# A one-core ViT block with routed experts: the last loop body reordered, first expert rows turned earlier, final sums cut in two

## The chip, the cores and the metric

The kernel runs on one core of one Trainium2 chip. The metric is the device time of one execution in microseconds (us), as the median of several runs. Engines are called PE (TensorE), DVE (VectorE), ACT (ScalarE), POOL (GpSimd) and SP (SyncE).

## The reference

```python
h = patches @ W.T + b + pos            # 64 images of 96x96, 36 patches of 768 each, 256 channels
h = concat([cls_tok, h])               # 37 tokens per image, 2368 in all
h = h + attention(layernorm(h))        # 16 heads of 16, causal, then Wo
h = h + ffn(layernorm(h))

# ffn on all tokens, x = layernorm(h):
scores = sigmoid(x @ gate_w.T); s = scores + gate_bias            # 16 experts in 4 groups
keep the 2 groups with the greatest max of s; choose 4 experts by s in them
y = sum over the 4 chosen e of scores[e] * (silu(x @ w1[e].T) * (x @ w3[e].T)) @ w2[e].T
z = (silu(x @ ws1.T) * (x @ ws3.T)) @ ws2.T                       # shared expert
ffn = y + z                                                       # everything float32
```

## The kernel before

**Groups of images.** The 64 images are done in 8 groups (ITERS) of 8 images, 296 tokens (three tiles of 128, 128 and 40 rows). A loop body b overlaps three stages: patches and projections of group b+1, attention of group b, and back end (output product, second norm, gate, routing, scatter of rows) of group b-1. Each engine has its own order of this work, written out by hand in its `body` and, for group 7's attention with group 6's back end, in its `last_body`. Semaphores tie the engines together, and each engine's queue runs strictly in order.

**Attention.** It goes in units u of two images (28 to 31 in the last body). PE: `scores(u)`. DVE: `off_max(u)` takes off the row maximum. ACT: `exponentials(u)`. DVE: `sums_of(u)` gives the reciprocal sums. POOL: `normalize`. PE: `probabilities(u)` turns them, ACT copies them, PE: `attend(u)`, ACT and DVE: `attended(u)` write the result as a high and a low part. `heads_apart` (DVE and POOL) spreads the keys for a unit. `project` is the output product Wo, `residual` adds it and takes the moments on DVE, `norm` (POOL) makes scale and shift, `norm2` (ACT) applies them, `turn2`/`turned2` turn the result for the gate, `logits` (PE) and `gate` (ACT) give the scores.

**Routing.** DVE picks groups and experts in `groups_kept` and `experts_chosen`; PE counts in `rank`; DVE finds a place for each token and expert in `pages_needed` and `places`, which end with `dest`. POOL then sends the group's normed rows to these places in DRAM, `to_pages`: 12 indirect DMAs of up to 128 rows for each group, one group later than the attention. A page holds 128 rows of one expert; there are 89 pages. `find_full`, `full_pages`, `find_places`, `order` and `find_order` find the 24 pages that are full after group 5, so that these can be worked off first.

**Expert steps.** After the bodies come 54 steps (STEPS) of two blocks of 128 rows each, 19 blocks of the shared expert and 89 pages: blocks 0 to 7 are shared, 8 to 15 are pages 0 to 7, 16 to 23 shared, 24 to 39 pages 8 to 23, then the pages from 24 on, then 3 shared. Step k: PE `up(k)`, `turn_rows(k+2)`, `turn_gated(k-1)`, `down(k-2)`; ACT `silu(k)`, `high(k+2)`, `gated_high(k-1)`, `weighted(k-2)`; DVE `gated(k)`, `low(k+2)`, `gated_low(k-1)`, `shared_result`. Each float32 product is three products of high and low parts. `turn_rows` turns the rows of a block, `high` and `low` split them. Group 7's back end runs inside the first steps at TURN2_AT, LOGITS_AT, ROUTE_AT and RANK_AT, and so does the rest of group 6's routing. `facts_of` (DVE) reads expert and token numbers of eight pages, when these have landed.

**POOL and SP in the steps.** POOL runs `scatter(q)` for each page, in order, which sends the weighted result of page q to `expert_rows`; group 6's `to_pages` stand ahead of scatter 0, group 7's 12 between scatter 7 and scatter 8. SP loads the blocks into a ring of 16; it loads block 40 and later only when all scatters of `to_pages` have landed.

**Final sums.** For each of 19 tiles of 128 tokens, SP loads the four expert results (`expert_rows(s)`), DVE adds them and the shared result in three adds (`add_up`), PE turns the sum (`sum_up`), ACT copies it, SP stores it. This happens from step 34 on, at ADD_AT[s], and for the last tiles after the steps.

```python
DONE_AT = [max(n, FULL + E) for n in FIRST]
    ADD_AT.append(max(filled // 2 + 7, ADD_AT[-1] + 1 + s % 2 if s else 0))
```

## Time and profile before

| | us |
|---|---|
| median of 3 runs | 542.11 (541.06 to 543.73) |
| profiled execution, its own time | 542.73 |
| its span, first to last instruction | 540.8 |
| PE busy in the span | 467.5 (86%) |
| DVE busy | 381.2 (70%) |
| POOL busy | 296.9 (55%) |
| ACT busy | 251.9 (47%) |
| mean granted clock of PE | 0.897 |

The span is 1.9 us shorter than the execution's own time. The profile gives times from the start of the span; the bodies run to about 333, the expert steps from there to about 525. The granted clock is a share of full speed: 1.00 is 2.4 GHz, 0.50 is 1.2 GHz.

### The profile page before, as it was taken

To read this page: it belongs to the slowest core of one execution; us is meant where nothing else is said; L and a number is where in the kernel's file an instruction comes from. 1 tells how busy PE (TensorE), PEld (TensorE's weight loads), DVE (VectorE), ACT (ScalarE), POOL (GpSimd) and SP (SyncE) were. 2 spreads that over 40 slices of the span, in tenths; PEclk is the share of its full clock that TensorE was granted. 3 is DMA by queue.
4 is the path that set the end of the run, shared out by engine and by line. 5 is a ranking of instruction groups with operands and counts; after the bars stand their busy time and mean duration, and the time that the engine had idled before them with its cause. 6 is when DMAs were issued, how large, how long until landed. Compare 5 with 4: busy or idle time off the path is not lost.

```text
span 540.8 us, 13603 instructions
## 1 busy us (share of the span) xinstructions
PE 467.5 (86%) x4464; PEld 405.2 (75%) x4464; DVE 381.2 (70%) x1061; ACT 251.9 (47%) x575; POOL 296.9 (55%) x340
## 2 busy tenths in 40 slices
PE   2698899997998998998989786788995999999982
PEld 1486786875977977878859575688995999888871
DVE  2525558978788797888887857657752556777765
ACT  0432445433444534443443342454562777666651
POOL 0412435267567577676676682253674667655560
PEclk9978899997897997997998856797997999999995
DMA  9480705218137045153164154553437767998554
GB/s 311 118 277 27 221 12 171 86 51 273 40 85 259 28 135 203 57 174 134 59 207 138 38 172 108 159 172 89 144 103 212 209 190 228 308 294 268 182 157 150
DMA packets 57843, 84.50 MB, mean 156 GB/s; under 512 B 8299, under 2 KB 47087, under 8 KB 57648
## 3 DMA queue, kind: packets, MB, share of 16 engines
q1 hardware_dynamic: 47840, 62.69, 38.4%
q0 software_dynamic: 8368, 20.03, 10.3%
q10 hardware_dynamic: 1568, 0.91, 0.6%
q8 instruction: 39, 0.64, 0.5%
q14 instruction: 28, 0.23, 0.2%
HBM read 43.92 MB, written 41.64 MB: 158 GB/s over the span
## 4 chain that ended last, share of the span: by engine, by line
PE 61%; DVE 17%; issue 7%; POOL 6%; DMA 4%; ACT 3%; SPq 1%; DVEq 0%; POOLq 0%; ACTq 0%
PE mid L1346 11%; PE mid L1329 8%; PE mid L1331 7%; PE mid L1330 7%; PE ps_s L1329 4%; PE ps_pt L1413 3%; PE ps_o L1427 3%; PE ps_s L1331 3%; PE ps_s L1330 3%; PE ps_pt L1574 3%; POOL expert_pages L551 2%; PE ps_s L1402 2%; DVE fr L1233 2%; DMA arena<-in_xT_dram 2%; PE mid L1446 1%
## 5 line engine op out<-in xcount | busy, mean ns | idle before, releaser
L619 POOL DMA_INDIRECT expert_rows<-arena x89 | 88.2, 991 | 62.4 <-ACT arena L840 45.2
L551 POOL DMA_INDIRECT expert_pages<-arena,dest x96 | 94.6, 986 | 39.0 <-issue 27.0
L1346 PE MATMUL mid<-wp_s,arena 128*128 128x256 f32 (+1 forms) x288 | 69.6, 400 | 10.6 <-DMA arena<-in_xT_dram 10.6
L1346 PEld LDWEIGHTS mid<-wp_s,arena 128*128 128x128 f32 (+1 forms) x288 | 49.4, 176 | 28.6 <-issue 14.9
L1329 PE MATMUL ps_s<-wexp_h,fr 128*128 (+1 forms) x216 | 65.4, 303 | 5.6 <-DVE fr L1233 4.3
L1331 PE MATMUL ps_s<-wexp_h,fr 128*128 (+1 forms) x216 | 62.2, 288 | 0.0
L1330 PE MATMUL ps_s<-wexp_l,fr 128*128 (+1 forms) x216 | 62.1, 287 | 0.0
L1329 PE MATMUL mid<-w_h,fr 128*37 128x256 f32 (+2 forms) x176 | 54.5, 310 | 1.6 <-DVE fr L951 0.7
L515 POOL TENSOR_TENSOR arena<-arena,rinv 101x592 f32<-101x592 f32 x32 | 38.6, 1216 | 30.7 <-DVE rinv L945 30.4
L1239 DVE TENSOR_TENSOR arena<-arena,ps_s 128x256 f32<-128x256 f32 x54 | 22.6, 418 | 44.5 <-ACT arena L822 43.0
L1330 PE MATMUL mid<-w_l,fr 128*37 128x256 f32 (+2 forms) x176 | 52.5, 298 | 0.0
L1331 PE MATMUL mid<-w_h,fr 128*37 128x256 f32 (+2 forms) x176 | 52.3, 297 | 0.0
L1329 PEld LDWEIGHTS ps_s<-wexp_h,fr 128*128 128x128 f32 x216 | 42.5, 197 | 9.7 <-issue 8.3
L507 POOL TENSOR_TENSOR arena<-arena,qmask_s 128x296 f32<-128x296 f32 x32 | 24.5, 771 | 43.2 <-PE ps_s L1402 27.1
L822 ACT ACTIVATE arena<-ps_s 128x256 f32<-128x256 f32 x54 | 20.8, 384 | 51.7 <-PE ps_s L1331 44.8
L1233 DVE TENSOR_TENSOR fr<-ps_pt,fr 128x512 fp32r<-128x512 f32 x54 | 37.1, 689 | 10.0 <-ACT fr L815 9.6
L1330 PEld LDWEIGHTS ps_s<-wexp_l,fr 128*128 128x128 f32 x216 | 42.6, 197 | 0.0
L1331 PEld LDWEIGHTS ps_s<-wexp_h,fr 128*128 128x128 f32 x216 | 42.4, 196 | 0.0
L670 ACT ACTIVATE arena<-arena 101x592 f32<-101x592 f32 x32 | 22.8, 711 | 39.1 <-DVE arena L937 39.1
L840 ACT ACTIVATE arena<-mid,arena 128x256 f32<-128x256 f32 x89 | 37.5, 471 | 5.4 <-PE mid L1331 3.3
L815 ACT ACTIVATE fr<-ps_pt 128x512 fp32r<-128x512 f32 x54 | 32.2, 598 | 11.2 <-PE ps_pt L1574 9.1
L655 ACT ACTIVATE arena<-mid 128x296 f32<-128x296 f32 x32 | 13.3, 416 | 49.0 <-PE mid L1331 49.0
(176 smaller groups left out, 1243.3 us busy)
## 6 DMA issues: line engine op xcount, KB each, us to landing
arena<-expert_pages SPq DMA_DIRECT2D x89, 136.0 KB, 3.0
arena<-expert_rows SPq DMA_DIRECT2D x18, 512.0 KB, 4.2
expert_pages<-zero_s SPq DMA_DIRECT2D x6, 1224.0 KB, 9.8
arena<-in_wexp_dram SPq DMA_DIRECT2D x17, 384.0 KB
arena<-in_xT_dram SPq DMA_DIRECT2D x7, 888.0 KB, 6.0
arena<-normed_rows SPq DMA_DIRECT2D x18, 128.0 KB, 2.4
out_dram<-arena SPq DMA_DIRECT2D x18, 128.0 KB, 4.2
residual_rows<-arena SPq DMA_DIRECT2D x16, 128.0 KB, 2.1
```

The costliest lines, as they stand in the source:

```text
L507: pool.tensor_tensor(bdk[:, u % 2, 1].rearrange("p m (h k) -> p m h k", h=HQ), kT[:, 1, 2 * p:2 * p + 2, None, :].to_broadcast([P, 2, HQ, N]),
L515: pool.tensor_tensor(probs(u), probs(u), rinv[0:SPAN, u % 2, :, None].to_broadcast([SPAN, HEADS, N]), ALU.mult).then_inc(S["s_norm"], 1)
L551: pool.indirect_dma_start(out=pages, out_offset=bass.IndirectOffsetOnAxis(ap=dest[0:ROWS[t], i % 2, t, k:k + 1], axis=0), in_=xrow[0:ROWS[ ...
L619: pool.indirect_dma_start(out=yk, out_offset=bass.IndirectOffsetOnAxis(ap=homes_i[:, q:q + 1], axis=0), in_=ystage[:, q % YRING], in_offse ...
L670: act.activation(probs(u), probs(u), ACT.Exp).then_inc(S["s_exp"], 1)
L815: act.activation(x_h[:, k % 2].rearrange("p m c t -> p (m c t)"), ps_pt[:, 512 * (k % 2):512 * (k % 2) + 512], ACT.Copy).then_inc(S["xh_ok ...
L840: act.activation(ystage[:, q % YRING], mid[1 + k % 2][:, D * (m % 2):D * (m % 2) + D], ACT.Copy, scale=facts[:, q, 0:1]).then_inc(S["ye_ok ...
L1233: dve.tensor_tensor(x_l[:, k % 2].rearrange("p m c t -> p (m c t)"), ps_pt[:, 512 * (k % 2):512 * (k % 2) + 512], x_h[:, k % 2].rearrange( ...
L1329: pe.matmul(o, stat_h, mov_h, start=first, stop=False)
L1330: pe.matmul(o, stat_h, mov_l, start=False, stop=False)
L1331: return pe.matmul(o, stat_l, mov_h, start=False, stop=last)
L1346: m = pe.matmul(bank("patch", i, t)[0:ROWS[t], 0:D], x_s[:, c, tile(t)], wp_s[:, c], start=(c == 0), stop=(c == PC - 1))
```

## The change

- In all four `last_body` orders the four attentions come one after the other. On PE, group 6's turns come behind `probabilities(31)` and `full_pages` behind `attend(31)`; `logits(6)` and `order()` come behind the last body, ahead of group 7's `project`. POOL spreads `normalize` between and ahead of group 5's scatters; six of these come last. DVE does `residual(6, t)` one by one; `groups_kept(6)` and `experts_chosen(6)` move into steps 0 and 1, `pages_needed(6)` and `places(6)` from step 0 to 2, and PE's `rank(6)` to step 2. DVE's `split_experts` of the last expert now stands ahead of `attended(31)`.
- `turn_rows(0)`, `high(0)` and `low(0)` stand ahead of group 7's output product, `turn_rows(1)` right behind it. For this the buffers x_h, x_l, g_h and g_l are laid out anew, so that the ones of step 0 don't lie over what the product reads.
- The waits for the two PSUM banks of `down` move from ahead of the steps into `down(0)` and `down(1)`.
- Group 7's back end inside the steps comes one step later.
- `add_up` is cut: `pairs_added(s)` (the first add) stays in step ADD_AT[s], the other two come in the next step behind `gated`. PE's `sum_up` and ACT's `turned_sum` come one step later, and one tile more is summed behind the steps.

```diff
-TURN2_AT, LOGITS_AT, ROUTE_AT, RANK_AT = 2, 3, 4, 6
+TURN2_AT, LOGITS_AT, ROUTE_AT, RANK_AT = 3, 4, 5, 7
-LATE = sum(at <= STEPS for at in ADD_AT)
+LATE = sum(at <= STEPS - 1 for at in ADD_AT)
...
@@ gpsimd, last_body @@
                 heads_apart(b, 1)
-                to_pages(c - 1, 0, 1, 2)
+                to_pages(c - 1, 0, 1)
+                heads_apart(b, 2)
                 normalize(b, 0)
-                heads_apart(b, 2)
                 heads_apart(b, 3)
+                to_pages(c - 1, 2)
                 normalize(b, 1)
+                to_pages(c - 1, 3, 4)
+                normalize(b, 2)
+                to_pages(c - 1, 5)
                 norm(c, 1, "h2", "x2_ok")
+                normalize(b, 3)
                 result_places(c)
-                to_pages(c - 1, 3, 4, 5)
-                normalize(b, 2)
-                to_pages(c - 1, 6, 7, 8)
-                normalize(b, 3)
-                to_pages(c - 1, 9, 10, 11)
+                to_pages(c - 1, 6, 7, 8, 9, 10, 11)
@@ scalar, last_body @@
                 exponentials(u + 2)
+                probabilities(u + 1)
+                attended(u + 1)
+                exponentials(u + 3)
+                probabilities(u + 2)
+                attended(u + 2)
                 for t in range(TILES):
                     norm2(c, t)
-                probabilities(u + 1)
-                exponentials(u + 3)
-                attended(u + 1)
+                probabilities(u + 3)
                 turned2(c, 0)
                 turned2(c, 1)
-                probabilities(u + 2)
-                attended(u + 2)
+                attended(u + 3)
+                act.wait_ge(S["v_ps"], PAIRS * ITERS)
+                act.wait_ge(S["qk_ps"], 4 * ITERS)
+                high(0)
                 gate(c)
                 split_expert(NE - 1)
-                probabilities(u + 3)
-                attended(u + 3)
@@ vector, last_body @@
+                heads_apart(b, 1)
                 off_max(u)
-                heads_apart(b, 1)
+                heads_apart(b, 2)
+                sums_of(u)
+                off_max(u + 1)
                 residual(c, 0)
-                sums_of(u)
-                heads_apart(b, 2)
-                off_max(u + 1)
-                residual(c, 1)
-                residual(c, 2)
                 sums_of(u + 1)
                 heads_apart(b, 3)
                 off_max(u + 2)
+                residual(c, 1)
                 attended(u)
                 sums_of(u + 2)
                 off_max(u + 3)
+                residual(c, 2)
                 attended(u + 1)
+                sums_of(u + 3)
                 find_full()
-                sums_of(u + 3)
                 attended(u + 2)
-                groups_kept(c)
-                find_places()
                 split_experts(range(2 * ITERS, NE))
                 attended(u + 3)
-                experts_chosen(c)
+                find_places()
+                low(0)
                 find_order()
@@ vector, steps @@
                 if k < STEPS:
                     gated(k)
+                for s in in_step(k - 1, range(LATE)):
+                    add_up(s)
...
                 if k == 0:
+                    groups_kept(ITERS - 2)
+                if k == 1:
+                    experts_chosen(ITERS - 2)
+                if k == 2:
                     pages_needed(ITERS - 2)
                     places(ITERS - 2)
...
                 for s in in_step(k, range(LATE)):
-                    add_up(s)
+                    pairs_added(s)
@@ tensor, last_body and behind it @@
                 attend(u + 1)
+                probabilities(u + 2)
+                attend(u + 2)
+                probabilities(u + 3)
                 for t in range(TILES):
                     turn2(c, t)
-                probabilities(u + 2)
-                logits(c)
-                attend(u + 2)
+                attend(u + 3)
                 full_pages()
-                probabilities(u + 3)
-                order()
-                attend(u + 3)
...
+            pe.wait_ge(S["pt_ok"], PAIRS * ITERS)
+            turn_rows(0)
+            logits(ITERS - 2)
+            order()
             for t in range(TILES):
                 project(ITERS - 1, t)
+            turn_rows(1)
             pe.wait_ge(S["s_sub"], PAIRS * ITERS)
-            pe.wait_ge(S["pt_ok"], PAIRS * ITERS)
             pe.wait_ge(S["o_ok"], PAIRS * ITERS)
-            for b in range(1, 3):
-                name, n = read_by(max((use for use, (on, _) in uses.items() if on == b), key=turns.index))
-                pe.wait_ge(S[name], n)
-            turn_rows(0)
-            turn_rows(1)
-            rank(ITERS - 2)
@@ tensor, steps @@
+                if k == TURN2_AT - 1:
+                    rank(ITERS - 2)
...
-                for s in in_step(k - 1, range(LATE)):
+                for s in in_step(k - 2, range(LATE)):
                     sum_up(s)
```

## Rows read from the trace of the kernel before

**Rows 1.** Windows: us, busy time of each engine, granted clock, DMA share, GB/s.
```profile
299.30:333.00 33.70, 24.59 (x285) 20.16 (x285) 24.90 (x80) 10.04 (x21) 20.36 (x23) 0.60 0.34 104
...
460.00:525.00 65.00, 60.26 (x488) 56.57 (x487) 48.25 (x118) 43.82 (x111) 39.40 (x40) 1.00 0.77 244
```

**Rows 2.** TensorE's waits, 299.3 to 333: total, times, longest (us).
```profile
PE mid L1533 <- DVE arena L1167: 2.9, 1, 2.9
```

**Rows 3.** Timeline of the last body: start us, us, engine and line.
```profile
312.21 1.58 ACT L704 ACTIVATE arena<-arena,shift,rstd 128x256 f32<-128x256 f32 x3 [0.78 <-POOL shift L533]
...
315.00 2.60 SPq L383 DMA_DIRECT2D arena<-normed_rows  x4
...
321.00 1.21 POOL L515 TENSOR_TENSOR arena<-arena,rinv 101x592 f32<-101x592 f32 x1
...
322.36 1.66 PE L1413 MATMUL ps_pt<-id_s,arena 101*101 101x101 f32 x8
...
327.13 0.98 PE L1427 MATMUL ps_o<-arena 101*32 101x37 f32 x32
...
328.86 0.58 PE L1329 MATMUL mid<-w_h,fr 128*128 128x256 f32 x1 [0.74 <-DVE fr L951]
```

**Rows 4.** Timeline: group 7's first and last scatter of 12, DVE and PE after them.
```profile
384.88 0.96 POOL L551 DMA_INDIRECT expert_pages<-arena,dest  x1 [0.30 <-issue]
...
398.72 0.91 POOL L551 DMA_INDIRECT expert_pages<-arena,dest  x1 [0.30 <-issue]
...
412.11 0.19 DVE L1255 TENSOR_TENSOR arena<-arena 128x32 f32<-128x32 f32 x1 [8.21 <-DMA arena<-expert_pages]
...
414.55 0.66 PE L1601 MATMUL ps_o<-id_s,arena 128*128 128x128 f32 x2 [4.87 <-DVE fr L1243]
```

**Rows 5.** Groups by line, 299.3 to 333: busy us, mean ns.
```profile
L1446 PE MATMUL mid<-gate_s,arena 128*128 128x16 f32 x12 | 2.6, 366 | 0.0
...
L641 ACT ACTIVATE wexp_h<-arena 128x768 fp32r<-128x768 f32 x1 | 0.8, 846 | 0.0
```

**Rows 6.** Timeline of DVE: first and last of each routing part; the expert split.
```profile
322.99 0.40 DVE L957 TENSOR_SCALAR lg<-lg 128x48 f32<-128x48 f32 x1
...
325.45 0.17 DVE L979 TENSOR_SCALAR kneg<-grank 128x12 f32<-128x12 f32 x1
...
326.80 0.95 DVE L1074 TENSOR_TENSOR wexp_l<-arena,wexp_h 128x768 fp32r<-128x768 f32 x1
...
328.72 0.20 DVE L984 TENSOR_TENSOR sm<-biased,kneg 128x48 f32<-128x48 f32 x1
...
331.34 0.16 DVE L1012 TENSOR_SCALAR arena<-topi 128x12 f32<-128x12 uint32 x1
...
341.94 0.17 DVE L1022 TENSOR_TENSOR count<-mid,count 128x16 f32<-128x16 f32 x1
...
345.98 0.17 DVE L1068 CAST dest<-arena 128x12 int32<-128x12 f32 x1
```

**Rows 7.** Timeline: first up product, DVE's first and last of steps 1 and 2.
```profile
336.98 0.55 PE L1329 MATMUL ps_s<-wexp_h,fr 128*128 128x256 f32 x1 [0.63 <-DVE fr L1233]
...
346.07 0.41 DVE L1239 TENSOR_TENSOR arena<-arena,ps_s 128x256 f32<-128x256 f32 x1
...
349.54 0.75 DVE L1277 TENSOR_TENSOR arena<-mid,arena 128x256 f32<-128x256 f32 x2
```

**Rows 8.** Group 6's first scatter; durations (ns, min/median/max) of all 96.
```profile
347.05 1.10 POOL L551 DMA_INDIRECT expert_pages<-arena,dest  x1 [9.98 <-DVE dest L1068]
...
L551 POOL DMA_INDIRECT expert_pages<-arena,dest x96: 903/960/1719, 113.1 to 398.7; - x96
```

**Rows 9.** Timeline around one sum, and TensorE's waits from 455 to 526.
```profile
462.64 0.38 PE L1640 MATMUL mid<-id_s,arena 128*128 128x128 f32 x2
463.78 0.38 PE L1329 MATMUL ps_s<-wexp_h,fr 128*128 x1 [0.76 <-DVE fr L1233]
...
PE ps_s L1329 <- DVE fr L1233: 3.7, 8, 0.8
```

More of the change, by code:

```diff
@@ L248, in build @@
             turns += [("patch", a, t) for t in range(TILES) if front_on]
-            turns += [("turn2", c, n) for n in range(2) if back_on] + [("lg", c, 0)] * back_on
-            turns += [("full", c, 0), ("order", c, 0)] * (b == ITERS - 1)
+            turns += [("turn2", c, n) for n in range(2) if back_on] + [("full", c, 0)] * (b == ITERS - 1)
+            turns += [("lg", c, 0)] * back_on + [("order", c, 0)] * (b == ITERS - 1)
             turns += [("turn1", a, n) for n in range(2) if front_on] + [("qk", a, n) for n in range(2) if front_on]
@@ L780, in body, with high @@
                     values(a, 3)
+            def high(k):
+                act.wait_ge(S["tr_ps"], k + 1)
+                if k >= 2:
+                    act.wait_ge(S["up_ps"], k - 1)
+                act.activation(x_h[k % 2].rearrange("p m c t -> p (m c t)"), ps_pt[:, 512 * (k % 2):512 * (k % 2) + 512],
+                               ACT.Copy).then_inc(S["xh_ok"], 1)
             def last_body():
@@ L850, in _ @@
             act.wait_ge(S["wo_ps"], TILES * ITERS)
-            high(0)
             high(1)
@@ L1294, in _ @@
             dve.wait_ge(S["wo_ps"], TILES * ITERS)
-            low(0)
             low(1)
@@ L1605, in down @@
                 pe.wait_ge(S["gl_ok"], k + 1)
-                if k >= 2:
+                if k < 2:
+                    name, n = read_by(max((use for use, (on, _) in uses.items() if on == 1 + k), key=turns.index))
+                    pe.wait_ge(S[name], n)
+                else:
                     shared = shared_before(2 * (k - 1))
@@ L1660, in _ @@
                     rank(ITERS - 1)
-                for s in in_step(k - 1, range(LATE)):
+                for s in in_step(k - 2, range(LATE)):
                     sum_up(s)
```

39 lines of the change are left out of this document (18 added, 21 removed).

## The prediction

> **What bounds the kernel now.** I read the windows of the stretches first, then the chain that ended last, PE's waits in each stretch, and the timelines around the places where the chain leaves PE. Through the first seven bodies the chain stays on PE, and the change doesn't touch them. It touches three stretches.
>
> The first is the last body, 299.3 to 333. PE is busy for 24.6 of 33.7 us, at a mean granted clock of 0.60, so it mostly waits and runs at its lower level (1.2 GHz) [rows 1]. The reader should see its worst wait: order() stands in PE's queue ahead of the fourth attend and waits 2.9 us for DVE [rows 2], and attend(31), the output products of image group 7 and the first expert rows all stand behind it [rows 3].
>
> The second is what the expert steps wait for in their middle. POOL issues 12 scatters of group 7's tokens from 384.88 to 399.63, behind the scatter of page 7. SP may load pages from number 24 on only when they have landed. DVE then sits idle for 8.21 us until 412.11 and TensorE stalls with it [rows 4]. So from step 17 on all times are set by when POOL starts those 12 scatters, and PE's own lead in the steps before is worth nothing beyond that.
>
> The third is 460 to 525, with PE busy for 60.3 of 65.0 us at full clock [rows 1]. The chain reaches the end through it and then through a tail (last page scatter, load of the sums, store) which the change leaves at its length.
>
> **The last body, step by step.** I lay the new queues over the old durations. u counts pairs of images, 28 to 31 here.
> - DVE does heads_apart(1) and (2) while it waits anyway, and takes the residuals of group 6 one at a time between the softmax steps in place of two together. POOL no longer has three scatters ahead of normalize 28 and two triples ahead of 30 and 31. Each scatter takes 0.96 and 0.30 of issue [rows 4, 8]. Laid out in order: sums for u=28 are ready at 303.4, u=29 at 307.05, u=30 at 311.45, u=31 at 315.6. The norm of group 6 on POOL stands ahead of normalize(31), and it ends at 316.35, so normalize(31) starts at 316.4. Before, it started at 321.00 [rows 3]. The same 12 scatters of group 5 still end at about 325.7, as six of them now come last.
> - probabilities(31) takes 1.7 [rows 3] from 317.65, the three turns 1.5, attend(31) 1.0, so attend(31) ends at 321.8. Before, it ended at 328.1 [rows 3]. That is 6.3 us gained.
> - It is given back at once. DVE's split_experts(16) now stands ahead of attended(31), and waits for ACT's split_expert(16), which stands behind gate(6), behind logits(6), behind turn_rows(0). turn_rows(0) waits for the first shared rows: SP issues these about 2.2 us after the first norm2, as before (312.21 to 315.00 [rows 3]). norm2 moves to 316.6, so the issue is at 319.35, and the second block lands at about 322.4. From there: turns 0.8 to 323.2; logits 2.6 at the low clock [rows 5] to 325.85; gate 0.25; ACT's split 0.85 [rows 5] to 327.0; DVE's split 0.95 [rows 5] to 328.0; attended 0.3; find_places 1.2 (325.62 to 326.80 in the rows, the end of L979 to the start of L1074 [rows 5, 6]) to 329.55; order 0.3. project(7) starts at 329.85, which is 1.0 **later** than before (328.86 [rows 3]).
> - From project to the first up product took 8.1 us (328.86 to 336.98 [rows 3, 7]), with PE waiting for the residuals and then for high(0) and low(0). Now these two are done, and DVE's work on the residuals doesn't hold up the turn of block 1: project 3.95, turn_rows(1) 0.8, so up(0) starts at 334.6, a gain of 2.4.
>
> **Steps 0 to 4.** Before, DVE did the routing of group 6 mostly in the body: groups 2.6 us (322.99 to 325.62), experts 2.8 (328.72 to 331.50), and pages and places 4.2 (341.94 to 346.15) in step 0 [rows 6]. Now all 9.6 us stand in steps 0, 1 and 2. up(0) ends at 336 (full clock) to 337.2 (half). With silu, gated, high and low DVE comes to groups_kept at about 338.1 (339.2 at half clock). Then 2.6 + 4.2 for its own work in steps 1 and 2 (346.07 to 350.29 before [rows 7]) + 2.8 + 4.2 give 352.0 to 353.1; I take 352.6 for the end of places(6), against 346.15. PE waits about 2.6 us at turn_gated(3) for it. turn2(7) and logits(7) come one step later, so up(5) starts at 356.4 to 357.3 in my layout, 1 to 2 us earlier than in the timeline before. The cover of this DVE work is the time in each step in which DVE waits for PE; where it is used up, as here, PE waits.
>
> **Steps 5 to 9 and POOL.** The order of places(7) and page 7 turns around. Before, places(7) (step 7) held up gated(8) and gated_low(7), and so down(7), the weighting of page 7 and its scatter, right ahead of 384.88. Now places(7) is in step 8, behind gated_low(7). A step of PE takes 2.9 us at full clock (60.26 us for the 21 steps 34 to 54 [rows 1]). From up(5) at 356.4 this gives up(6) at 359.3 and up(7) at 362.1; PE then waits 1.9 in step 7 for gated_low(5) and for chosen, so up(8) comes at 367.6, up(9) at 370.6, down(7) ends at 373.7 and page 7 is weighted at 374.6. If PE falls to the low level over some 7 us of this, as it ran in the last body, it is 378. POOL now comes later to it: group 6's 12 scatters start at 352.6 + 0.9 = 353.5 (dest to the first issue, 346.15 to 347.05 [rows 6, 8]), one each 1.27 us, so until 368.6, then eight page scatters at 1.29, to 378.9. The 12 scatters of group 7 could start at 379.0 where POOL bounds, at 380.6 where PE does with the lower clock. Against 384.88 that is 5.9 and 4.3; the layout leaves out small stalls, and PE waits enough in steps 2 to 4 to lose its clock, so I take **4.3**. DVE's facts wait carries it to the end one for one, because PE and DVE have 4.9 and 8.2 us of slack there [rows 4]. The bounds: 0, if page 7 is no earlier than now, and 5.9.
>
> **Sums in two pieces.** sum_up(s) on PE waits at the end of a step for add_up(s), and the loads of the next step's expert numbers stand behind it in the same queue. The rows show it: the sum's turns at 462.64, the next up at 463.78 after 0.76 idle, a wait of this kind 8 times for 3.7 us in all [rows 9]. Now sum_up comes one step later, with its data ready, and the wait goes. What is late next: the release of y_in comes a step (3 us) later too, so SP loads expert_rows later, with page loads behind them; these have a lead of several steps. DVE's two last adds move ahead of low(k+2), which PE needs two steps later; DVE is busy for 48.3 us of these 65 [rows 1], so it has room to catch up. Bounds 0 and 4.7 (all idle time in 460 to 525 [rows 1]); I take **3.1**. The sixth-last sum moves from step 54 into the tail: three adds of DVE in time in which DVE waits for the last pages, so nothing.
>
> **A rule against it.** The 12 scatters of group 6 now run beside other DVE work than before, and one scatter of the 96 took 1.719 us against a median of 0.960 [rows 8]. The Trainium skill, SBUF — State Buffer, "Who interferes with whom", says that DVE and GpSimd share a port pair as an exclusive lock, and that a DVE instruction with two SBUF inputs blocks a GpSimd one that reads SBUF. By that rule the adds of routing and sums would stretch POOL's queue, which this change makes nearly critical; the trace hardly shows it, as the median scatter is within 0.06 of the shortest.
>
> **The sum.** 4.3 + 3.1 = 7.4 off the profiled execution: its span of 540.8 becomes 533.4, its time of 542.73 (1.9 around the span) 535.3. It stood 0.6 above the median of the three runs, 542.11, so **534.7** for the median.
>
> **The rivals.**
> - *Given back early (PE paces page 7).* DVE's 9.6 us in steps 0 to 2 and the cold clock leave page 7 only 1 to 2 us earlier. For it speaks that up(5) gains only 1 to 2. Against it, that places(7) now comes behind page 7. Time: 542.1 - 1.5 - 3.1 = 537.5.
> - *The sums' wait only moves* (to low(k+2), or to expert_rows which SP now loads later): 542.1 - 4.3 = 537.8. Together with the first: 540.6, no change.
> - *Everything holds and the clock stays up*: 5.9 + 4.4 = 10.3, so 531.8.
> - *Slower: POOL's queue becomes the bound.* 20 scatters stand between the end of places(6) and group 7's. The reserve is 5.9 us, 0.29 each. If they take the longest seen, 1.72 in place of 0.97, that is 15.0 us, so group 7's start comes 9.1 later than now; less 3.1 for the sums: 542.1 + 6.0 = 548.1. It decides for slower from 0.59 us more per scatter ((5.9 + 3.1 + 2.7) / 20). One scatter in 96 speaks for it, the median against it.
>
> **How the numbers follow.** Forecast as above 0.42; given back early 0.20; sums only move 0.13; both 0.08; everything holds 0.10; slower 0.07. The forecast's own range is 533 to 536.5. A range from 531.0 to 540.0 leaves out the slower case, most of "both", and a tail under 531. 0.5% is 2.7 us, about what a measurement of this kernel can tell from no change: faster means under 539.4, slower over 544.8. The chances of faster: 0.42 + 0.20 + 0.13 + 0.10, less a little for spread, and a little of "both": 0.83; same 0.10; slower 0.07.
>
> **What the profile after would show.** attend(31) ending near 322, DVE idle from 318 to 327 ahead of the expert split, order_ok near 330.7, up(0) near 334.6; places(6) ending at 352 to 353 and the first of group 7's scatters at 379 to 381; DVE's wait for the pages ending at 407 to 408; PE's waits behind sum_up gone, PE busy for over 98% there. The prediction is wrong if group 7's scatters start after 384, if places(6) ends after 356, or if a new wait for low or y_in stands in 460 to 525.

## The result and the profile after

The changed kernel took **530.69 us** (median of 4 runs, 527.23 to 535.65) against 542.29 us of the kernel before beside it (4 runs, 541.06 to 543.73), which is 0.979 of it. It is faster, as forecast, but 0.3 us below the forecast's range (531.0 to 540.0; forecast 534.7). Executions of either kernel differ by 7 to 11 us with the granted clock that they happened to get (0.90 in the mean at the low end, 0.93 at the high one), so most medians below mix the two, and every ratio, given with its 95% interval in brackets, takes only executions within 1.5% of the fastest of their kernel.

By that rule the ratio of this result is 0.971 [0.9657, 0.9764], and it is too good: it sets the changed kernel's three executions at 0.922 to 0.936 (528.18, 527.23 and a further one of 524.47) against a kernel before whose four took 541.06 to 543.73, as its later executions did at a clock of 0.901 or less. At the low end the changed kernel took 533.21, 535.65 and, in a further execution, 535.50: in the mean 534.8, which is 7.5 us less than 542.3. The two repetitions below give a ratio of 0.982 to 0.983.

The profiled execution after had a clock of 0.903 and took 533.21 us, with a span of 531.3. It is the one to lay beside the profile of before (clock 0.90, span 540.8, time 542.73). It is 9.5 us shorter, where the forecast for it was 7.4.

Windows of the changed kernel (us, busy time of each engine, granted clock, DMA share, GB/s), to lay beside [rows 1]:

```profile
299.30:333.00 33.70, 24.89 (x287) 21.23 (x280) 21.97 (x59) 10.51 (x21) 20.29 (x23) 0.65 0.38 117
460.00:515.00 55.00, 52.23 (x426) 49.53 (x424) 42.47 (x108) 38.59 (x97) 36.92 (x36) 1.00 0.78 242
```

The last body is no denser than before: PE is busy for 24.9 of 33.7 us again. Late in the steps PE is busy 95.0% of the time, against 92.7%; the forecast had over 98%.

Timeline of the changed kernel's last body, to lay beside [rows 3, 6, 7]. The columns are start, duration, engine, line, operation, and in brackets the idle time ahead of it and who ended it:

```profile
315.80 1.19 POOL L516 TENSOR_TENSOR arena<-arena,rinv 101x592 f32<-101x592 f32 x1
317.04 1.68 PE L1426 MATMUL ps_pt<-id_s,arena 101*101 101x101 f32 x8 [2.19 <-POOL arena L516]
318.64 1.79 SPq L384 DMA_DIRECT2D arena<-normed_rows  x4
319.87 0.98 PE L1440 MATMUL ps_o<-arena 101*32 101x37 f32 x32
321.05 1.09 PE L1585 MATMUL ps_pt<-id_s,arena 128*128 128x128 f32 x4
321.93 2.58 PE L1459 MATMUL mid<-gate_s,arena 128*128 128x16 f32 x12
324.65 0.83 ACT L643 ACTIVATE wexp_h<-arena 128x768 fp32r<-128x768 f32 x1
325.52 0.96 DVE L1078 TENSOR_TENSOR wexp_l<-arena,wexp_h 128x768 fp32r<-128x768 f32 x1 [7.81 <-ACT wexp_h L643]
327.90 0.26 PE L1546 MATMUL mid<-arena,ones_s 128*128 128x89 bf16 x1 [3.39 <-DVE arena L1171]
328.00 0.55 PE L1342 MATMUL mid<-w_h,fr 128*128 128x256 f32 x1
332.69 0.56 PE L1342 MATMUL ps_s<-wexp_h,fr 128*128 128x256 f32 x1
```

The fourth normalize moved from 321.00 to 315.80 and the fourth attend ended at 320.85 in place of 328.1. Then DVE stands still for 7.81 us ahead of split_experts(16), and project(7) starts only 0.86 us earlier than before, at 328.00. From there to the first up product it is 4.69 us in place of 8.1. The wait of PE ahead of order() that the change was to remove (2.9 us [rows 2]) stands there again, 3.39 us, now ahead of project(7).

POOL and DVE of the changed kernel through steps 2 to 17, to lay beside [rows 4, 8]. The two conversions to dest end places(6) and places(7); L621 is a page's scatter, L552 one of a group's twelve:

```profile
349.92 0.17 DVE L1072 CAST dest<-arena 128x12 int32<-128x12 f32 x1
375.27 0.17 DVE L1072 CAST dest<-arena 128x12 int32<-128x12 f32 x1
```
```profile
350.99 1.10 POOL L552 DMA_INDIRECT expert_pages<-arena,dest  x1 [15.57 <-DVE dest L1072]
...
366.17 1.07 POOL L621 DMA_INDIRECT expert_rows<-arena  x1 [0.30 <-issue]
...
371.82 0.98 POOL L621 DMA_INDIRECT expert_rows<-arena  x1 [0.71 <-ACT arena L845]
...
376.15 0.98 POOL L621 DMA_INDIRECT expert_rows<-arena  x1 [0.30 <-issue]
377.44 0.97 POOL L552 DMA_INDIRECT expert_pages<-arena,dest  x1 [0.30 <-issue]
...
391.27 0.91 POOL L552 DMA_INDIRECT expert_pages<-arena,dest  x1 [0.30 <-issue]
```
```profile
403.50 0.19 DVE L1258 TENSOR_TENSOR arena<-arena 128x32 f32<-128x32 f32 x1 [5.07 <-DMA arena<-expert_pages]
```
```profile
405.94 0.66 PE L1612 MATMUL ps_o<-id_s,arena 128*128 128x128 f32 x2 [3.49 <-DVE fr L1246]
```

places(6) ends 3.9 us **later** than before (350.09 against 346.15), and yet group 7's scatters start 7.4 us earlier (377.44 against 384.88). Between 366 and 377 POOL issues its scatters nearly back to back, idle 1.5 us for ScalarE's weighting in two places: TensorE's pace and POOL's queue bind at almost the same time. DVE's wait for the pages ends at 403.50 against 412.11.

PE's waits in the changed kernel, 460 to 515 (total, times, longest), to lay beside [rows 9]:

```profile
PE ps_o L1612 <- DVE fr L1246: 0.9, 1, 0.9
PE ps_s L1342 <- DVE fr L1183: 0.9, 2, 0.4
```

Of the 8 waits for DVE's low(k) [rows 9], 3.7 us in all, two are left, 0.9 us (L1183 is `low`, L1246 `gated_low`).

**The account.** I cut both spans at four rows: the last body's start (the end of places(5) on DVE, 298.92 and 298.43), the end of the facts wait (412.11 and 403.50), the last page scatter (526.41 and 515.23) and the span's end. The pieces differ by -0.49, -8.12, -2.57 and **+1.68**, in all -9.5. For the experiments I give the three last pieces, counted from the last body's start, because what lies ahead of it is the same code in every kernel and yet differs in length (the last section). The steps' piece runs from DVE's second instruction of facts_of, 0.2 us behind the wait's end.

### The profile page after: what moved, and what is told of

Same layout as the page of the kernel before. It is cut to its first block, busy times and chain, and to the rows that moved or that the text cites. A ratio compares the mean times of both kernels' runs of the same rounds, so it can differ in the third digit from the quotient of the medians.

```text
span 531.3 us, 13606 instructions
## 1 busy us (share of the span) xinstructions
PE 463.4 (87%) x4464; PEld 403.6 (76%) x4464; DVE 379.9 (72%) x1061; ACT 252.5 (48%) x575; POOL 299.0 (56%) x340
## 4 chain that ended last, share of the span: by engine, by line
PE 70%; DVE 12%; issue 5%; DMA 4%; POOL 4%; ACT 3%; SPq 1%; POOLq 0%; DVEq 0%; ACTq 0%
PE mid L1359 11%; PE mid L1342 9%; PE mid L1343 8%; PE mid L1344 8%; PE ps_s L1342 5%; PE ps_s L1344 4%; PE ps_s L1343 4%; PE ps_pt L1426 4%; PE ps_pt L1585 4%; PE ps_o L1440 3%; PE ps_s L1415 3%; PE ps_o L1612 2%; DMA arena<-in_xT_dram 2%; PE mid L1459 2%; DVE lg L961 1%
## 5 line engine op out<-in xcount | busy, mean ns | idle before, releaser
L552 POOL DMA_INDIRECT expert_pages<-arena,dest x96 | 94.7, 986 | 44.4 <-issue 26.5
L621 POOL DMA_INDIRECT expert_rows<-arena x89 | 90.4, 1015 | 45.3 <-ACT arena L845 27.6
L1183 DVE TENSOR_TENSOR fr<-ps_pt,fr 128x512 fp32r<-128x512 f32 x54 | 37.1, 688 | 8.0 <-ACT fr L788 7.8
```

Source lines behind the costliest of these rows:

```text
L552: pool.indirect_dma_start(out=pages, out_offset=bass.IndirectOffsetOnAxis(ap=dest[0:ROWS[t], i % 2, t, k:k + 1], axis=0), in_=xrow[0:ROWS[ ...
L621: pool.indirect_dma_start(out=yk, out_offset=bass.IndirectOffsetOnAxis(ap=homes_i[:, q:q + 1], axis=0), in_=ystage[:, q % YRING], in_offse ...
L1183: dve.tensor_tensor(x_l[k % 2].rearrange("p m c t -> p (m c t)"), ps_pt[:, 512 * (k % 2):512 * (k % 2) + 512], x_h[k % 2].rearrange("p m c ...
```

## The experiments

The theory after the result: (A) the end is set by POOL's start of group 7's twelve scatters; (B) what lets them start early is that places(7) no longer stands ahead of page 7 in DVE's queue; (C) the cut of the sums is worth its 3 us in the steps, and part of it is given back in the tail; (D) the last body itself loses its gain to DVE's expert split. In this table each row is one profiled execution, in us from the last body's start. "Facts to scatter" and "tail" are lengths.

```
kernel                 places(6)  places(7)  group 7's   facts    facts to   tail   sum
                       ends       ends       scatters             scatter
before                  47.23      79.20      85.96     113.41    114.08    14.39  241.88
change                  51.66      77.01      79.01     105.29    111.51    16.07  232.87
change (e1_again)       51.94      77.22      79.24     105.91    110.48    16.74  233.13
change (e12_again)      50.62      74.52      77.05     106.07    109.58    17.55  233.20
e2_one_piece            50.70      77.39      79.41     106.08    113.31    15.03  234.42
e3_pool_filler          51.94      77.30      84.84     111.22    109.74    18.39  239.35
e4_split_late           48.02      74.29      76.55     104.23    109.65    18.01  231.89
e5_no_shift             54.68      82.33      89.13     116.84    110.78    17.85  245.47
e6_cut_alone            47.23      80.22      87.00     113.57    111.23    18.18  242.98
e7_split_mixed          47.08      73.46      75.62     102.15    110.18    16.98  229.31
e8_split_one            47.19      72.57      74.58     100.65    114.30    14.95  229.90
e9_shift_alone          46.97      81.69      83.70     109.67    113.94    16.18  239.79
e10_body_alone          53.98      80.76      87.54     114.25    113.49    14.61  242.35
e11_mixed_early         48.33      73.69      74.86     101.73    109.48    16.45  227.66
```

**e1_again and e12_again: the change once more.**

> The changed kernel once more, for the size of its own scatter beside the other kernels of this job. Its first profiled execution had a span of 531.3 us at a mean granted clock of 0.903, while other executions took 524.5 to 528.2 us at 0.922 to 0.936. Theory A: the last 3 to 7 us of the gain come and go with TensorE's clock, in the two stretches where it fell to its lower level in the steps (343 to 353, 405 to 412), so a profile at a higher mean clock shows one of these stretches at full clock and is shorter by 2 to 6 us, all of it before 415. Rival B: the difference lies in DMA times in the tail (the last loads and stores), whatever the clock; then the times at 415 would be equal.

> The changed kernel once more, beside the three others on the same chip: 522 to 525 us in executions with a granted clock of 0.92 or more and 531 to 537 in those at 0.90 to 0.907, 7 to 10 us below the kernel before at the same clock, so a ratio of 0.980 to 0.986. Rival (the gain of 11.6 us in the first measurement was that of the change itself): a ratio of 0.978 or less at an equal granted clock.

Measured: 524.23 us (8 runs, 521.76 to 537.21) against 535.31, ratio 0.9821 [0.977, 0.9872], and 524.32 us (6 runs, 522.61 to 534.15) against 539.87, ratio 0.9834 [0.9775, 0.9892]. At a granted clock of 0.92 or more the runs take 521.8 to 525.5, the kernel before 530.4 to 534.3; at the low end they take 531.5 to 537.2 (0.900 to 0.907), the kernel before 537.9 to 544.3 (0.896 to 0.903). So between executions of like clock the change is worth 7 to 10 us. The profile of e1_again fell at the low end again (0.900, span 531.5) and could not test its theory A; e12_again's did (0.930, span 523.6), and the theory fell: the difference does not lie in the stretches of the steps that it names, but ahead of the last body (the last section). The rival of e12_again, a ratio of 0.978 or less, is not borne out, though the interval just reaches it. The three profiles of the change need 232.9, 233.1 and 233.2 us from the last body's start to the end, against 241.9: 9 us, within 0.3 of each other.

**e2_one_piece: the sums in one piece again, all else as changed.**

```diff
-LATE = sum(at <= STEPS - 1 for at in ADD_AT)
+LATE = sum(at <= STEPS for at in ADD_AT)
 # sum_up, turned_sum: in_step(k - 2, ...) -> in_step(k - 1, ...); add_up right behind pairs_added
```

> The changed kernel with the sums in one piece again, one step earlier, as before. Theory A (the cut takes PE's wait for the sum out of its queue, a term put at 3.1 us): 2.5 to 3.5 us slower than the changed kernel, with some 8 waits of PE of 0.4 to 0.8 us back. Rival B (the tail gives the gain back, since the last loads land later and one more sum stands behind the steps): within 1 us. Rival C (the wait only moved to low or to the load of the rows): the same time, with waits of another name in the changed kernel.

Measured: 527.44 us (522.62 to 536.87, 12 runs), ratio 0.9868 [0.9821, 0.9914]. From facts to the last page scatter 113.31, as before; the tail 15.03. In the sum 1.2 to 1.6 us more than the change; the ratios of the executions, 0.9868 against 0.9821, differ by 2.5 us, within their intervals. That lies between theory A and rival B. Of the waits for DVE's low(k), seven are back (3.1 us in the 55 us from 450.42). So in this pair the cut is worth 1.2 to 2.5 us to the whole, not 3.1; e8_split_one below says how little that settles.

**e6_cut_alone: the cut alone, in the kernel before.**

```diff
+                for s in in_step(k - 1, range(LATE)):
+                    add_up(s)
...
-                    add_up(s)
+                    pairs_added(s)
 # and sum_up, turned_sum a step later
```

> The kernel before with one part of the change alone: the sums in two pieces. Theory (the wait behind the sums is real in every step in which one stands, but part of it is given back in the tail): from the end of the facts wait to the last page scatter takes 110 to 111.5 us in place of 114.1, the tail from that scatter to the end is 16 to 17.5 in place of 14.4, and the time is 1 to 2 us below the kernel before at an equal granted clock. The prediction's step (all of it stays): 3.1 us below. Rival (the wait only moves, to the low halves or to the loads of the sums): the time is the same, with the idle time of TensorE in 460 to 525 unchanged at 4.7.

Measured: 533.91 us (529.48 to 540.83, 6 runs), ratio 0.9961 [0.9905, 1.0018]: no difference that these runs can tell. The steps take 111.23 in place of 114.08 (-2.9), the tail 18.18 in place of 14.39 (+3.8, more than the theory had). Both signs of theory C are there, but in this profile all of the gain is paid back and 1.1 us more. So of the rival that the wait only moves, the form with `low` falls, and the form with the loads of expert_rows can't be told from what is seen here.

**e3_pool_filler: seven products on POOL ahead of group 7's scatters.** They write a tile of zeros that is no longer read, so they change nothing but POOL's time.

```diff
                 if q == GROUP:
+                    pool.wait_ge(S["pages_in"], 16 * CLEARS[-1])
+                    for n in range(7):
+                        if n: pool.wait_ge(S["filler"], n)
+                        pool.tensor_tensor(zero_s..., id_s..., col_s..., ALU.mult).then_inc(S["filler"], 1)
```

> The changed kernel with seven products of 128x256 on POOL into a scratch tile (zero_s, which nothing reads any more), right ahead of group 7's twelve scatters: some 0.7 us each, 5 us in all. It computes the same. Theory A (from step 17 on, all waits for when these scatters have landed): 4.5 to 5.5 us slower than the changed kernel, DVE's wait for the pages longer by as much. Rival B (PE's own work in the steps sets the end, and the scatters have slack): less than 1 us slower.

Measured: 540.02 us (537.74 to 540.57, 4 runs), ratio 1.0127 [1.0065, 1.0188]. All four lay at the low end (0.903 to 0.905), so this ratio, too, mixes clocks: there the kernel before takes 539.7 to 543.9, and the change 531.5 to 537.2. Timeline of POOL and of DVE in it:

```profile
377.89 5.65 POOL L636 TENSOR_TENSOR zero_s<-id_s,col_s 128x256 f32<-128x256 f32 x7
383.69 1.01 POOL L552 DMA_INDIRECT expert_pages<-arena,dest  x1 [0.15 <-issue]
```
```profile
409.85 0.19 DVE L1265 TENSOR_TENSOR arena<-arena 128x32 f32<-128x32 f32 x1 [9.74 <-DMA arena<-expert_pages]
```

5.8 us of delay on POOL (start 84.84 against 79.0) put the facts 5.2 to 5.9 us later and the end 6.1 to 6.5. DVE's idle time ahead of the facts grows from 5.07 to 9.74 us. Theory A holds one for one where the start comes later. Where it comes earlier, the facts need not follow: in e12_again the scatters start 2.0 us earlier than in the other two profiles of the change (77.05), and the facts come no earlier (106.07), as SP's first page load followed the last scatter by 4.9 us (386.19 behind 381.28) in place of 2.7.

**e5_no_shift: the later routing of group 7 undone.**

```diff
-TURN2_AT, LOGITS_AT, ROUTE_AT, RANK_AT = 3, 4, 5, 7
+TURN2_AT, LOGITS_AT, ROUTE_AT, RANK_AT = 2, 3, 4, 6
...
-                if k == TURN2_AT - 1:
+                if k == 1:
                     rank(ITERS - 2)
```

> One part undone: the second turn, the gate logits and the ranking of group 7 are back at steps 2, 3, 4 and 6, and rank of group 6 at step 1, so that places(7) stands in DVE's queue ahead of what page 7 needs; the new last body and the cut sums stay. Theory (the order of places(7) and page 7 is what lets group 7's scatters start early): page 7 is weighted after places(7) again, the first of those scatters starts 2 to 4 us later than 377.5, the facts wait ends that much later, and the time is 2 to 4 us above the changed kernel's at an equal granted clock. Rival (page 7 is early because the whole last body is): the first scatter starts within 1 us of 377.5 and the time is the same; it may even be lower, since DVE's routing of group 7 is out of the way a step sooner.

Measured: 535.41 us (533.86 to 546.07, 6 runs), ratio 1.0007 [0.9956, 1.0057]. **The whole gain is gone**, three times what theory B expected: 245.5 us from the last body's start, 3.6 more than before and 12.5 more than the change. Timeline of POOL and of DVE in it:

```profile
366.21 0.99 POOL L621 DMA_INDIRECT expert_rows<-arena  x1 [5.34 <-ACT arena L845]
...
373.28 0.98 POOL L621 DMA_INDIRECT expert_rows<-arena  x1 [1.86 <-DVE arena L1270]
374.56 0.99 POOL L621 DMA_INDIRECT expert_rows<-arena  x1 [0.30 <-issue]
375.86 0.96 POOL L552 DMA_INDIRECT expert_pages<-arena,dest  x1 [0.30 <-issue]
```
```profile
368.89 0.17 DVE L1072 CAST dest<-arena 128x12 int32<-128x12 f32 x1
```

(This body starts at 286.73.) places(7) ends at 369.06, and the scatters start 6.8 us behind it, as before; in the change it is 2.0. In that gap DVE makes up what stood behind places(7), and pages 6 and 7 follow. That is 4.8 us. The rest comes from further up: places(6) ends 3.0 and places(7) 5.3 us later than in the change. That the routing of both groups now piles up in steps 0 to 6 is the likely cause, but not shown alone: the granted clock was lower there as well (0.77 from 331.7 to 366.7, against 0.90 in the same stretch of the change).

**e9_shift_alone: that line alone, in the kernel before.**

```diff
-TURN2_AT, LOGITS_AT, ROUTE_AT, RANK_AT = 2, 3, 4, 6
+TURN2_AT, LOGITS_AT, ROUTE_AT, RANK_AT = 3, 4, 5, 7
```

> The kernel before with one part alone: the second turn, the gate logits, the routing and the ranking of group 7 one step later (3, 4, 5 and 7 in place of 2, 3, 4 and 6). Theory (the turned order of places(7) and page 7 is the part that lets group 7's scatters start early, and it needs no new last body): the first of these scatters starts 2 us behind the end of places(7) in place of 6.8, at most 83 us after the last body's start in place of 86.0, and the time is 2 to 5 us below the kernel before at an equal granted clock. Rival (it only works with the new last body, since without it page 7 itself is late): the scatters start at 85 to 89 and the time is the same or up to 3 us above.

Measured: 538.38 us (527.45 to 541.13, 14 runs) against 539.87, ratio 0.995 [0.9898, 1.0002]. The scatters start 2.0 us behind places(7), at 83.70 in place of 85.96, the facts are 3.7 us earlier, and 2.1 us of it reach the end (the tail was 16.18 in this execution). The turned order works without the new body, though its start missed the expected 83; most of the gain does not come, as page 7 is late: its scatter starts 82.4 us after the body's start, against 77.7 in the change, and POOL waits for ACT's weighting 3.59 us on the way.

**e10_body_alone: the new last body alone**, that is e5_no_shift with e2_one_piece's sums.

```diff
 # the edits of e2_one_piece and of e5_no_shift together
```

> The new last body alone: routing of group 7 back at steps 2 to 6, the sums in one piece. Theory (without the later routing, the routing of group 6 that left the body piles up with group 7's in steps 0 to 6 and holds page 7): as in e5_no_shift the first scatter of group 7 starts 87 to 90 us after the last body's start, the step stretch from the facts wait's end to the last page scatter is 113 to 114.3 us and the tail 14.4 to 15.0; the time is 1 to 4 us above the kernel before at an equal granted clock. Rival (e5_no_shift was slow for another reason, such as its lower clock in the last body): the first scatter starts at 80 to 84, and the time is 2 to 6 us below the kernel before.

Measured: 535.66 us (533.53 to 546.63, 12 runs), ratio 1.0043 [0.9986, 1.0101]. In the profile it is 0.5 us longer than before, with the start at 87.54, as the theory had it. Its last body ran at a higher clock than that of the change (0.76 against 0.66 over 35 us), so a cold clock there, the rival, is not what makes it slow. So the parts, each alone and each from one profiled execution, are worth +0.5 (body), -2.1 (later routing) and +1.1 (cut); body and later routing together are worth -7.5 (e2_one_piece), and all three -8.7 to -9.0. The ratios of the single parts are 1.0043, 0.995 and 0.9961, none clear of no change, so the signs of these three are open; that the pair and the whole are worth several us is not. The first two only work as a pair: the new body moves group 6's routing into steps 0 to 2, and group 7's routing a step later likely makes the room for it. What is called the body here still holds several edits (the order of the attentions, the earlier turn of the first rows, the moved PSUM waits), which no run takes apart, except for the expert split in the next one.

**e4_split_late: DVE's expert split behind find_order.**

```diff
-                split_experts(range(2 * ITERS, NE))
                 attended(u + 3)
                 find_places()
                 low(0)
                 find_order()
+                split_experts(range(2 * ITERS, NE))
```

> The changed kernel with DVE's expert split moved from ahead of attended(31) to behind find_order. Theory A (this split, which waits for ACT's copy behind the gate, holds up the output product by the 3.4 us that PE waits for order()): group 7's output product starts 3 us earlier, at about 325, places(6) ends 3 us earlier, group 7's scatters start 2 to 3 us earlier, and the time is 2 to 3 us less than the changed kernel's. Rival B (page 7 is paced by the steps in between, or by rows 8 and on that are not there yet): the product starts earlier, but the time is within 1 us.

Measured: 530.56 us (518.76 to 533.46, 7 runs), ratio 0.9758 [0.9685, 0.9831]. project(7) and up(0) come 3.6 us earlier than in the change (25.93 and 30.62 from the body's start, against 29.57 and 34.26), places(6) 3.6, group 7's scatters 2.5, the facts 1.1 to 1.8, the end 1.0 to 1.3 in the profile; by the ratios, 0.9758 against 0.9821, the end gains 3.4, where 2 to 3 were expected. Theory D holds, and at each further stage something else takes part of the gain: first POOL's queue, then the landing (SP's first page load is 4.1 us behind the last scatter, in place of 2.7). The next two kernels share this code up to the facts and have them 3 to 5 us earlier than the change.

**e8_split_one and e7_split_mixed: e4_split_late, with all sums in one piece, and with those of tiles 11 to 13 alone in one piece.**

```diff
+CUT = 11
-                for s in in_step(k - 2, range(LATE)):
+                for s in in_step(k - 2, range(CUT)) + in_step(k - 1, range(CUT, LATE)):
                     sum_up(s)
```

> The kernel e4_split_late with all sums in one piece. Theory (cut sums are worth 3.1 to 3.6 us in the steps, of which 1.7 to 3 are given back in the tail): 0.5 to 1.5 us above e4_split_late at an equal granted clock, with the tail at 14.4 to 15 us and 113 to 114 us from the facts wait's end to the last page scatter. Rival (the cut keeps all of its gain, and the tail's length differs from run to run): 3 us above e4_split_late. Second rival (it gives all back): the same time.

> The kernel e4_split_late, and the sums cut in two pieces only for the first 11 tiles: those of tiles 11, 12 and 13 are in one piece again, so that the buffers of the sums come free a step earlier for the last loads. Theory (the longer tail comes from loads of tiles 13 to 15 that are issued later and collide with the last scatters): the loads of tiles 14 and 15 are issued 5.5 and 3.5 us or more ahead of the last page scatter, the tail is 15 us or less in place of 16 to 18, the steps keep all but 0.5 us of the cut's gain, and the time is about 1.5 to 2.5 us below e4_split_late at an equal granted clock. Rival (the tail is set by the stores and the sums themselves, whenever their loads are issued): the tail stays at 16 to 18 and the time rises by 0 to 1 us.

Measured: e8_split_one 522.19 us (519.19 to 535.35, 6 runs), ratio 0.9748 [0.9689, 0.9807]; e7_split_mixed 530.42 us (518.57 to 532.49, 6 runs), ratio 0.9711 [0.9641, 0.9781]. The medians mix the two clocks; at 0.928 to 0.933 they take 519.2 to 520.0 (one 524.4) and 518.6 to 519.2, at 0.904 to 0.912 532.8 to 535.4 and 529.8 to 532.5. The ratio of e7_split_mixed is the lowest of the experiments. Its steps are as short as with all sums cut (110.18), but its tail is 16.98 where the theory had 15.

e8_split_one has steps of 114.30 and a tail of 14.95, as expected, yet in the whole it is 2.0 us **shorter** than e4_split_late (229.90 against 231.89), where 0.5 to 1.5 us longer was expected; by the ratios, 0.9748 and 0.9758, the two are equal. The difference arises ahead of the facts, where e4_split_late, e7_split_mixed and e8_split_one run the same code and yet have them at 104.23, 102.15 and 100.65. So two profiles of one code can differ there by up to 3.6 us (0.8 in the three of the change), and a smaller difference between single profiles shows nothing by itself.

The cut acts only from step 34 on, so it is better read from the facts on. Four pairs of kernels differ in the cut alone. In all of them it shortens the steps (by 1.8 to 4.7 us) and lengthens the tail (by 1.0 to 3.8). The two together come to -0.8 to -1.2 (the change against e2_one_piece), +0.9 (e6_cut_alone against before), -1.6 (e4_split_late against e8_split_one) and +0.5 (e5_no_shift against e10_body_alone). By the ratios the cut is worth between 0.5 us more and 2.5 us less, never clear of the intervals. So what it is worth to the whole stays open, its sign included.

**e11_mixed_early: group 7's scatters ahead of page 6's.**

```diff
-                if q == GROUP:
+                if q == GROUP - 2:
```

> The kernel e7_split_mixed with the 12 scatters of group 7 ahead of page 6's scatter in place of page 8's. Theory (the end is set by POOL's start of these scatters): they start right behind places(7), about 1 us after its end in place of 2.1, the facts wait ends as much earlier, and the time is about 1 us below e7_split_mixed at an equal granted clock. Rival (pages 6 and 7, now scattered 15 us later, hold the results' ring and with it the weighting of pages 12 and 13): the facts wait ends earlier but a new wait of ScalarE and TensorE gives 1 us or more back, and the time is the same or above.

Measured: 526.98 us (515.82 to 531.21, 6 runs) against 539.87. Only one of its runs had the higher clock, so no ratio is given. The scatters start 1.2 us behind places(7), and from the body's start it takes 227.66 us, 1.65 less than e7_split_mixed and 14.2 less than before: the shortest of all. The start is 0.8 us earlier than in e7_split_mixed and the facts 0.4, where the theory had 1 us. Its executions at 0.905 took as long as those of e7_split_mixed there (530.9 and 531.2 against 531.0 and 531.4), so the gain over that kernel is not shown; that over before is (14.2 us), and likely that over the change (5.2 us in the profile). The new wait that the rival had on ScalarE does not show in the time.

**What lengthens the tail.** SP's queue at the end, of before (first fence) and of the change (second). Each load of expert_rows but the last is 512 KB; the last page scatter is at 526.41 and 515.23:

```profile
520.24 0.33 SPq L426 DMA_DIRECT2D arena<-expert_rows  x1
...
522.79 0.33 SPq L426 DMA_DIRECT2D arena<-expert_rows  x1
...
529.04 0.33 SPq L426 DMA_DIRECT2D arena<-expert_rows  x1
```
```profile
511.15 0.33 SPq L427 DMA_DIRECT2D arena<-expert_rows  x1
...
513.48 0.33 SPq L427 DMA_DIRECT2D arena<-expert_rows  x1
...
519.20 0.33 SPq L427 DMA_DIRECT2D arena<-expert_rows  x1
```

The load of 519.20 waits until the last scatter has landed. That takes 3.97 us, with a load of 512 KB issued 1.75 us ahead of the scatter; before it took 2.63, with the nearest load 3.62 us ahead. The buffer's release a step later is what moves that load. In all seven profiled executions with the cut sums the load is 1.75 us ahead and the landing takes 3.9 to 4.9 us. In the five with one piece it is 3.6 to 4.1 ahead and takes 2.3 to 2.7. Of the two mixed ones, with the load 3.6 ahead, e11_mixed_early took 2.54, as the theory has it, and e7_split_mixed 3.80, against it. So the collision is likely the cause of 1.3 to 2 us, and not shown. A second wait in the tail, of 0 to 2.7 us for the second of the last three loads, comes and goes with either form of the sums and stays unexplained.

## Why the prediction was right and wrong

- **The direction and the main mechanism held.** The end goes by POOL's start of the twelve scatters (e3_pool_filler) and by how soon they have landed, and places(7) no longer holds up page 7 (e5_no_shift, e9_shift_alone).
- **The last body held, 0.6 to 2.5 us early all along.** normalize(31) 315.80 (forecast 316.4), end of attend(31) 320.85 (321.8), DVE idle from 317.7 to 325.5 (318 to 327), project(7) 328.00 (329.85), up(0) 332.69 (334.6), end of places(6) 350.09 (352.6). That the gain would be given back through split_experts(16) was right, and e4_split_late showed it. That project would be 1.0 us later than before was wrong: it is 0.9 earlier, as the shared rows came sooner (turns at 321.05 in place of 322.4) and logits and split followed. (SP issued these 2.8 us behind the start of norm2, before and after; the forecast writes 2.2, but lays out 2.75.)
- **The step that failed is the first term of the sum, 4.3 us for the start of group 7's scatters; it is 7.4.** The start came at 377.44, ahead of both of my bounds (379.0 by POOL, 380.6 by PE with the lower clock). Two things did it. places(6) ended 2.5 us earlier than laid out, which moves POOL's bound to 376.5. And I had PE run at its lower level for some 7 us of the way to page 7 and took that side: the lower level did come (0.69 in the mean from 343 to 353), but ahead of that way; from 353 to 376 the clock was 0.99, and page 7 was scattered at 376.15, in POOL's rhythm. The upper bound of 5.9 was taken from the same layout, so the range had no room for the layout itself being late by 2 us. The wait for the pages then gained 1.2 us more (8.6), as SP's first page load followed the last scatter by 2.7 us in place of 3.6 (394.00 behind 391.27; 402.31 behind 398.72).
- **The second term, 3.1 us for the sums, was right in the steps (2.6; 2.9 in e6_cut_alone) and wrong in the whole.** That the change leaves the tail "at its length" failed: 16.07 in place of 14.39. I had named the later release of y_in and put its cost at nothing, as the loads "have a lead of several steps". The last loads have none, since nothing is left behind them. What reaches the end is 0.9 us in this profile, and over four pairs of kernels not even the sign is sure. PE busy "for over 98%" was wrong too (95.0%), and did not follow from the forecast's own sum, as 60.26 of 65.0 less 3.1 us is 97.4%.
- **Together** 8.1 + 2.6 - 1.7 + 0.5 (an earlier start of the last body) = 9.5 against 7.4. That alone would give 532.6 for the median by my own reckoning, inside the range. The rest, down to 530.69, is that two of the four runs had the higher clock (0.922 and 0.923). The forecast had no term for the clock of an execution, and the times it started from, 541.06 to 543.73, all lay at the low end. That the low-end executions average 534.8, next to the forecast 534.7, is luck in part: the first term was too small and the second too large.
- **Rivals.** "Given back early" fell. Of "the sums' wait only moves" the form with low(k+2) fell, and the form with the later loads of expert_rows came true in part (1.7 of 2.6 us here, all of it in e6_cut_alone). "Everything holds and the clock stays up" (531.8) came nearest in time, but not for its reason: the clock was low in the last body again (0.65 in the windows). "POOL's queue becomes the bound" was right in part, as POOL now binds together with PE, but its price was not there: group 6's twelve scatters, from 350.99 to 365.86, took 0.96 us in the mean, in both kernels. The one of 1.72 us that the rival priced for all twenty is the second of group 5's in the last body, in both kernels (301.12 before, 300.62 with 1.71 after). The Trainium skill, SBUF — State Buffer, "Who interferes with whom", says that a DVE instruction with two SBUF inputs contends with a GpSimd one that reads SBUF. The same section reports a probe in which `tensor_tensor` did not stall a DMA, which the forecast left out. This trace agrees with the probe, as none of group 6's twelve scatters took longer than 1.10 beside DVE's routing work.

## What to carry to other kernels

Where two engines work down queues written by hand, look first at which block of work stands ahead of the last one needed for the next group; moving it one place was worth more here than shortening the stage, and neither paid much without the other. A buffer that is released one step later can be free in the middle of a pipeline and cost time at its end, so price the last uses apart. And run each part alone and each part missing before crediting any: in single profiled executions the parts here are worth +0.5, -2.1 and +1.1 us alone and -8.7 to -9.0 together. Compare only executions of like clock, or count from a row behind which the kernels differ.

## What the runs showed of the hardware

The granted clock of the seven bodies that no kernel here alters differs from execution to execution of the same program. Windows of the first profile of the change, and of e12_again, up to and from the last body's start:

```profile
0.00:298.43 298.43, 265.98 (x2807) 218.35 (x2808) 222.43 (x611) 124.07 (x275) 163.76 (x199) 0.91 0.44 139
298.43:531.30 232.87, 197.44 (x1660) 185.22 (x1658) 157.48 (x451) 128.40 (x300) 135.26 (x141) 0.89 0.60 185
```
```profile
0.00:290.40 290.40, 260.90 (x2806) 213.93 (x2807) 222.49 (x611) 124.16 (x275) 163.58 (x199) 0.94 0.45 143
290.40:523.60 233.20, 192.22 (x1660) 180.39 (x1658) 157.46 (x451) 128.41 (x300) 135.52 (x141) 0.92 0.59 184
```

The whole difference of the two spans, 7.7 us, lies in the first stretch (8.0 us, clock 0.91 against 0.94); DVE, ACT and POOL are busy for the same time in both. In the second stretch the clock differs too (0.89 against 0.92): PE is busy 5.2 us less at the higher one, and the length is the same, so there the saving fell where PE waits for others. Why an execution gets the one clock or the other stays open.
